# A fused attention and quantized feed-forward layer: second key block in quarters of C, scale columns spread earlier, last tile normalized on two engines

**Trace summary.** One profiled execution on the slowest core, in us unless ns is written; L12 is line 12 of the kernel. 1 busy time (PEld: TensorE's weight loads), 2 busy tenths in 40 slices (PEclk: granted clock), 3 DMA queues, 4 the chain that ended last, 5 costly groups with the idle time before them and its releaser, 6 DMA issues.

```text
span 3777.7 us, 55619 instructions; the slowest of 8 cores (3755.7 to 3777.7 us)
## 1 busy us (share of the span) xinstructions
PE 3619.5 (96%) x18157; PEld 1682.4 (45%) x18464; DVE 2387.5 (63%) x3096; ACT 1742.0 (46%) x1644; POOL 148.9 (4%) x93
## 2 busy tenths in 40 slices
PE   6999999999999999898899999999999998999998
PEld 2444444444444443444445555555554543444444
DVE  2337878787777777777666666666666545446352
ACT  2119989888888887222334333333333321001011
POOL 1210000000000000222000000000000000000000
PEclk9999999999999999999999999999999999999999
DMA  8411323111111114444545544544544427688782
GB/s 269 153 54 26 71 57 71 34 37 35 37 34 37 29 34 154 126 128 134 181 162 176 162 162 163 164 154 162 184 149 162 129 99 267 214 287 259 245 299 113
DMA packets 206515, 511.40 MB, mean 135 GB/s; under 512 B 45344, under 2 KB 144032, under 8 KB 177184
## 3 DMA queue, kind: packets, MB, share of 16 engines
q1 hardware_dynamic: 201248, 482.66, 38.5%
q0 software_dynamic: 4992, 25.17, 3.9%
HBM read 430.06 MB, written 111.28 MB: 143 GB/s over the span
## 4 chain that ended last, share of the span: by engine, by line
PE 77%; DVE 8%; issue 7%; DMA 4%; ACT 3%; DVEq 1%; POOL 0%; SPq 0%; ACTq 0%; POOLq 0%
PE pS L124 44%; PE pV L124 23%; PE pM L124 10%; ACT pring L124 2%; DVE xt L124 1%; DVE tree L124 1%; DMA hraw<-h_d 1%; DMA slab<-w2T_d 1%; DVE hraw L124 1%; DVE pring L124 1%; DVE qpre L124 1%; DVEq L122 1%; DVE q2c L124 1%; DVE lnw L124 1%; DMA stg<-wvb 0%
## 5 line engine op out<-in xcount | busy, mean ns | idle before, releaser
L124 ACT ACTIVATE pring<-pS,betaM 128x1024 bf16<-128x1024 f32 x1024 | 1097.0, 1112 | 140.4 <-PE pS L124 111.8
L124 PE MATMUL pS<-xqT,wT 128*128 128x512 bf16 x3679 | 825.9, 379 | 5.4 <-issue 0.2
L124 PE MATMUL pS<-qh,k_fm 128*128 128x512 bf16 x2018 | 603.7, 379 | 22.5 <-ACT pring L124 5.3
L124 PE MATMUL pV<-pring,v_tm 128*128 128x512 bf16 x2001 | 593.7, 379 | 3.9 <-DVE pvraw L124 0.4
L124 PEld LDWEIGHTS pS<-xqT,wT 128*128 128x128 bf16 x3776 | 364.9, 98 | 419.3 <-issue 1.0
L124 PE MATMUL pS<-slab,hq 128*128 128x512 bf16 x1936 | 425.6, 381 | 18.6 <-DVE hst L124 8.2
L124 PE MATMUL pV<-xqT,wT 128*128 128x512 bf16 x1801 | 407.9, 380 | 3.1 <-issue 0.2
L124 DVE TENSOR_TENSOR tree<-pring 128x2048 bf16<-128x2048 bf16 x256 | 310.3, 1212 | 89.8 <-ACT pring L124 84.4
L124 ACT ACTIVATE sgl<-gt,s1a 128x512 f32<-128x512 f32 x176 | 127.0, 722 | 454.8 <-DVE gt L124 454.8
L124 PE MATMUL pM<-xo,wq 128*128 128x512 bf16 x991 | 319.9, 380 | 4.3 <-DMA wq<-wqb 2.6
L124 PEld LDWEIGHTS pS<-qh,k_fm 128*128 128x128 bf16 x2048 | 183.4, 97 | 311.5 <-issue 144.4
(11 more groups left out here) (113 smaller groups left out, 3055.4 us busy)
## 6 DMA issues: line engine op xcount, KB each, us to landing
wraw<-w SPq DMA_DIRECT2D x88, 1024.0 KB, 5.4
slab<-w2T_d SPq DMA_DIRECT2D x128, 704.0 KB, 9.7
w2raw<-w SPq DMA_DIRECT2D x16, 2816.0 KB, 11.4
h_d<-hst SPq DMA_DIRECT2D x176, 256.0 KB, 5.4
hraw<-h_d SPq DMA_DIRECT2D x32, 1408.0 KB, 9.1
stg<-xb SPq DMA_DIRECT2D x32, 1024.0 KB, 6.0
w2T_d<-w2Ts SPq DMA_DIRECT2D x16, 1408.0 KB, 7.7
wq<-wqb POOLq DMA_DIRECT2D x32, 512.0 KB, 5.2
```

The source lines that it names most:

```text
L124: ins = getattr(e, meth)(*args, **kw)
```

**Starting point.**

| what | value |
|---|---|
| median of the timed runs | 3786.78 us |
| the profiled execution's own time | 3779.28 us |
| its span, slowest core | 3777.7 us |
| TensorE busy | 3619.5 us, 96% |
| VectorE, ScalarE busy | 2387.5 us (63%), 1742.0 us (46%) |
| TensorE, share of the chain that ended last | 77% |
| granted clock of the cores | 0.988 to 0.99 |

**Computes.**

```python
x = L0_attn_x                                  # (4, 4096, 2048) f32
x = _layernorm(x + _L0_attn_ref(x, wq, bq, wk, bk, wv, bv, wo, bo))
x = _layernorm(x + _L0_ffn_ref(x, w_gate_up, w_down))

# attention: 16 heads, 4 key/value heads of 128, additive mask, softmax
q = (x @ wq.T + bq); k = (x @ wk.T + bk); v = (x @ wv.T + bv)
p = softmax(q k^T * scale + tril(ones)); out = (p @ v) @ wo.T + bo
# feed-forward: 8 bit rounding per row of x, of both weights, and of h
gate, up = split(Q(x) @ Q(w_gate_up).T)        # Q(v) = round(v / s) * s,
h = silu(gate) * up                            # s = max|v| of the row / 127
y = Q(h) @ Q(w_down).T
```

**Patch.** Four parts. The four loads of small constants (key and query bias, score offsets, value bias) are issued behind the key weights and block 0 instead of ahead of them. The key products of block 1 run quarter by quarter of C over four banks, as block 0 does, with the squares, maxima and the loads of block 2 regrouped. The spreading of scale columns (x_cols) is split from the transposes (x_row): it is listed behind the first of four products of tiles 5, 9 and 13, and in step 1 instead of step 2 for the fourth. The last tile's normalization is split, 768 columns on ScalarE and 1,280 on VectorE, with one store each.

```diff
-        D(ldc, bk[:], bk_d)            # ahead of the first load of weights
-        D(ldc, bq[:], bq_d)
-        D(ldc, beta[:], beta_d)
-        n_c = D(ldc, bvb[:], ...)
 ...
             load_x(0, cc)
+        D(ldc, bk[:], bk_d)
+        D(ldc, bq[:], bq_d)
+        D(ldc, beta[:], beta_d)
+        n_c = D(ldc, bvb[:], ...)
         for cc in range(4):
             wv_t[cc] = stage(wv_d[cc], "a", ...)
 ...
+            elif o == 1:
+                bs = [(bn + i) % 6 for i in range(4)]
+                bn += 4
+                for cc in range(4):
+                    for kv in range(KV):
+                        tk[kv] = k_mm(o, kv, bs[kv], range(cc * 4, cc * 4 + 4))
+                for kv in range(KV):
+                    k_ev(o, kv, bs[kv], tk[kv])
+                    load_x(o + 1, kv)
+                k_sq(o, 0)
+                k_sq(o, 1)
+                for tt in range(4):
+                    kv_done[o] = v_mm(o, tt, bn % 6, range(NC))
+                    v_ev(o, tt, bn % 6, kv_done[o])
+                    bn += 1
 ...
+        def x_cols(k, tmp, w):
+            for j in range(4):
+                c = k * 4 + j
+                xc_t[k] = V("tensor_scalar", tmp[:, j * 128:(j + 1) * 128],
+                            onesf32[:], sx_all[:, c:c + 1], None, ALU.mult,
+                            w=[t_o, sx_t[k * 4 + 3]] + list(w) + tr_prev
+                            if j == 0 else ())
 ...
+                if ob == 0 and tt % 4 == 1 and tt > 1:
+                    x_cols(tt // 4 - 1, rows_tmp, [norm_t[NH - 1]])
                 if ob == 2:
                     if tt % 4 == 1 and tt > 1:
-                        x_row(tt // 4 - 1, rows_tmp, half(pV, 0),
-                              [norm_t[NH - 1]])
+                        x_row(tt // 4 - 1, rows_tmp, half(pV, 0))
 ...
             if s == 1:
                 x_transposes(NT - 1)
                 finish_h(0)
+                x_cols(3, hst[3], [x2_st[NT - 1]])
             if s == 2:
 ...
-                x_row(3, hst[3], half(pM, b), [x2_st[NT - 1]],
-                      [trb["ev"][b]])
+                x_row(3, hst[3], half(pM, b), [trb["ev"][b]])
 ...
+            m = 768
+            ta = A(y[:, 0:m], y[:, 0:m], AF.Identity, bias=l[:, 3:4],
+                   scale=l[:, 2:3], w=[t])
+            tv = V("tensor_scalar", y[:, m:C], y[:, m:C], l[:, 2:3],
+                   l[:, 3:4], ALU.mult, ALU.add, w=[t])
+            D(so_[tt % 4], rows[:, m:C], y[:, m:C], w=[tv])
+            y_free[tt] = D(so_[tt % 4], rows[:, 0:m], y[:, 0:m], w=[ta])
```

More of the change, by code:

```diff
@@ L331, in _build @@
                                                        [9, 8]]), 1.0, w=[t_e])
-        D(ldc, bk[:], bk_d)
-        D(ldc, bq[:], bq_d)
-        D(ldc, beta[:], beta_d)
-        n_c = D(ldc, bvb[:], bass.AP(bv_d.tensor, bv_d.offset,
-                                     [[0, 128], [1, KVD]]))
         lst = [_s(f"lst{i}") for i in range(3)]
@@ L370, in _build @@
             load_x(0, cc)
+        D(ldc, bk[:], bk_d)
+        D(ldc, bq[:], bq_d)
+        D(ldc, beta[:], beta_d)
+        n_c = D(ldc, bvb[:], bass.AP(bv_d.tensor, bv_d.offset,
+                                     [[0, 128], [1, KVD]]))
         for cc in range(4):
@@ L563, in _build @@
                 kv_done[o] = tk[3]
+            elif o == 1:
[13 more added lines that the diff above has]
+                    bn += 1
+                    if tt == 1:
+                        k_max(o, 0)
+                        k_max(o, 1)
+                        k_sq(o, 2)
+                        k_sq(o, 3)
+                    if tt == 3:
+                        k_max(o, 2)
+                        k_max(o, 3)
             else:
@@ L947, in x_transposes, with x_row @@
                 xev[tt] = t
-        def row_of(cols, dst, tmp, wcol, ps, wps):
+        t_row, sx_t, xc_t = {}, {}, {}
+        tr_prev = []
+        def x_cols(k, tmp, w):
[5 more added lines that the diff above has]
+                            if j == 0 else ())
+        def x_row(k, tmp, ps, wp=()):
+            nonlocal tr_prev
             tr = None
[L952 to L955, removed]
             for j in range(4):
@@ L958, in row_of @@
                        tmp[:, j * 128:(j + 1) * 128], idf32[:],
[L959 to L972, removed]
+                       w=[xc_t[k], n_id, pv_cp[NH - 1]] + tr_prev + list(wp)
+                       if j == 0 else (), last=(j == 3))
+            t_row[k] = V("tensor_copy", rowb[:, k * 512:(k + 1) * 512],
+                         ps[:, 0:512], w=[tr])
             tr_prev = [tr, t_row[k]]
@@ L1436, in layer_norm @@
                   l[:, 2:3], ALU.mult, ALU.mult, w=[t])
[L1437 to L1440, removed]
+            rows = out_d[tt * 128:(tt + 1) * 128, :]
+            if tt < NT - 1:
+                t = A(y[:], y[:], AF.Identity, bias=l[:, 3:4],
+                      scale=l[:, 2:3], w=[t])
+                y_free[tt] = D(so_[tt % 4], rows, y[:], w=[t])
+                return
+            m = 768
+            ta = A(y[:, 0:m], y[:, 0:m], AF.Identity, bias=l[:, 3:4],
+                   scale=l[:, 2:3], w=[t])
+            tv = V("tensor_scalar", y[:, m:C], y[:, m:C], l[:, 2:3],
+                   l[:, 3:4], ALU.mult, ALU.add, w=[t])
+            D(so_[tt % 4], rows[:, m:C], y[:, m:C], w=[tv])
+            y_free[tt] = D(so_[tt % 4], rows[:, 0:m], y[:, 0:m], w=[ta])
         ev_n = 0
```

**Effect.** New time over old: 0.9979, so close to no change.

The changed kernel takes 3777.41 us, against 3785.8 us before in the same runs: a ratio of 0.9979 with a 95% interval of 0.9969 to 0.9989, so about 8 us less (4 to 12). The forecast was 3776 us, 11 us under the kernel before.

What follows compares the result with a forecast made beforehand. The prediction took TensorE, busy 96% of the span, as the bound. Its terms, start 1, output projection 7, gate and up 2 and end 1, summed to 11 us saved, so 3776 us, with a range of 3764 to 3788.

Steps and rivals of the forecast that it cites:

- TensorE is the bound: Whole kernel: TensorE is busy 96% of the span, so the change can only take away its waits at four places.
- The start, 1 us for the constants and nothing for the quarters: Start: quarter order removes no wait; weights issued ahead of the constants save 1.7 us at most, counted as 1 us.
- four issues of 0.42 us: Start: issues spared by sending the weights ahead of the constants, 1.7 us at most.
- The output projection, 7 us: Tiles 5, 9, 13: earlier columns give up to 8 us, counted as 7 us since VectorE's other work comes 0.9 us later.
- a queue of evictions: Output projection: VectorE itself is late, with the evictions of all products queued; TensorE waits 7.93 us in tile 13.
- the two evictions with statistics: Output projection: columns listed behind the first product overtake these on VectorE, 2.8 us a place; the rest of the wait stays.
- The fourth spreading, 2 us of 7.57: Gate and up, before the fourth x_row: columns pass one step's evictions, the copy to rowb stays; 2 us of TensorE's 7.57.
- The end, 1 us: Last normalization: 2.09 us of ScalarE become two halves side by side of about 0.9 us, with one more store; 1 us.
- The way to the other side, 3791 us: Columns delay evictions and norms 0.9 us a tile, two row buffers pass it on, block 1's banks wait for value evictions; 3791 us.

**Why the prediction was right, and which of its terms was too large.**

**The main cause.** The change saves 8 us (4 to 12) of 3786 because TensorE waits less at the places that it touches. By the stages of the traces the largest part is the waits for the spread scale columns at three places of the output projection: 3.2 of 6.7 us. With only these three spreadings moved from behind the third product to behind the first, the kernel took 0.9982 of the time before (0.9969 to 0.9994). The waits for the columns, summed over the three places and averaged over eight cores, were 14.1 to 17.9 us (mean 16.0) in the four kernels that keep the columns behind the third product (the one before, and others with only other parts of the change), and 9.9 and 10.9 us in the two with columns behind the first product; the projection took 275.9 and 272.7 us in the mean of the same kernels. The other parts are the constants behind the first weights (the keys of the third block of rows start at 92.8 us in place of 94.4, in the means of four and three kernels: 1.6 us), the fourth spreading (43.5 to 42.6 us for the first steps of the gate and up products, 0.9 us) and the halved last normalization (10.4 to 9.4 us from the last product to the end, 1 us). Together they are 6.7 us, within the measured interval.

How much of the whole time the three spreadings carry inside the changed kernel is not settled. With these three alone put back behind the third product, and all else of the change kept, two executions took 3779.32 and 3772.67 us, 3776.0 in the mean, where ten of the changed kernel took 3775.8 us in the mean and ten of the kernel before 3784.6 us: no loss shows. The output projection was 3.0 us longer there, but the down products were 2.0 us shorter. So it is shown that the earlier columns shorten the output projection, and on the kernel before also the whole time; that they bring the larger part of the 8 us is not shown.

**The range tells little.** The forecast of 3776 us lies 1.4 us from the measured 3777.41, but its range, 3764 to 3788, also holds the 3785.8 us of the kernel before, so it would have held with no effect at all. Of the 11 us that it forecast about 8 came; two of its four terms were about twice too large, one was too small. So the hit does not bear out the terms, and each is judged by itself below.

**TensorE is the bound, so only its waits count: nothing speaks against it.** The 1311.0 us from step 4 of the gate and up products to the first down product were the same to 0.1 us in all seven kernels.

**The start, 1 us for the constants and nothing for the quarters: right.** Moved alone, the constants gave 92.8 us, the quarters 94.5 us against 94.1. The gain of 1.6 us, read from the means, is about the upper bound that the forecast had set, four issues of 0.42 us. The first weights are requested 1.9 us sooner (1.06 us in place of 2.93 on core 2) and cast 4.5 us sooner, more than the issues alone; of this the transfers behind them take most back; why just so much is left was not separated.

**The output projection, 7 us: twice too large, 3.2 us measured.** This is the term that was mis-sized. The path was right to a tenth of a microsecond: from the start of a tile's first eviction to the transposes 5.37 us passed with the columns behind the third product and 2.6 us with them behind the first, the two evictions with statistics that the forecast counted at 2.8 us. Its reason for VectorE being late, a queue of evictions, was not the whole one: at tile 13 of the kernel before (core 2) VectorE stood idle for 4.53 us ahead of the tile's first eviction, until GpSimd had added the bias. At tile 5 it was busy, on seven of eight cores, as the forecast had it.

```profile
1726.20 0.69 DVE L124 TENSOR_TENSOR xt<-pS,xt 128x512 f32<-128x512 f32 x1 [4.53 <-POOL xt L124]
```

What it held fixed was not fixed: when that first eviction starts. It started 0.04 us ahead of the end of TensorE's third product in the mean of the four kernels with late columns, and 0.9 us behind it in the two with early ones. The traces fit this reading: TensorE came sooner, while the eviction waited for GpSimd, which waits for the load into one of two row buffers. In tiles 9 and 13 the changed kernel's first eviction was released by GpSimd's bias add on all eight cores. So the wait at a place fell by 1.9 us (5.3 to 3.5) and not by 2.8. A part of the 5.6 us of all three came back: TensorE's other waits in this stage grew from 10.7 to 13.3 us in the means, of which 2.1 us stand ahead of the transposes of weights in the last two tiles (6.6 to 8.7 us).

Is it the loop of the two row buffers then that sets the pace, so that no more was to be had? No: with the columns ahead of the first eviction, the waits for them fell to 4.9 us and the projection to 265.8 us, at 0.9969 of the time before (0.9957 to 0.9982). The loop takes a share, and what the change leaves standing at tiles 9 and 13 is the columns' place behind an eviction that waits for GpSimd. The Trainium skill, in "PSUM — Partial Sum Buffer", section "Engine vs sequencer instructions", calls the queue of VectorE strictly first in, first out; the trace agrees, as ready columns stood behind a waiting eviction, with 3.3 us of idle time ahead of it at tile 9 in the changed kernel's mean.

**The fourth spreading, 2 us of 7.57: right in kind, 1 us measured.** The forecast said that the copy to rowb keeps its place in VectorE's order and that the products wait for it. In the kernel before TensorE waited there for the columns on all eight cores, 5.8 us in the mean. In the changed kernel it waits for them on none, but 2.5 us at the same place for a copy of transposed weights, which the forecast had not counted, and then 2.8 us for the copy to rowb; what stands behind that copy first is transposes of weights.

**The end, 1 us: right.** 2.09 us of ScalarE became 1.03 us beside 0.95 us of VectorE, and the tail is 1.0 us shorter; the second store costs nothing that shows.

**The way to the other side, 3791 us: it did not happen.** The forecast gave no sum for this time. The later evictions and norms of the three tiles stand 0.86 us later in VectorE's order, but what TensorE pays for it is at most the 2.6 us by which its other waits in the output projection grew; and TensorE did not wait at all in block 1 by quarters, on any core.

**Left open: the down products took a part back.** The change touches only their last tile, and yet they took 628.3 us in the mean of the four kernels with columns behind the third product, 629.7 and 631.0 us in the two with columns behind the first, and 632.2 us with columns ahead of the first eviction; the split of the last normalization does not sort them so well (629.0 us with the split and late columns). TensorE's waits for slabs, the weights of these products, were 1.7 us in the mean of the four kernels and 3.1 us in that of the other three. In the changed kernel single cores took from 623 to 641 us, and the two longest waited 8.6 and 7.2 us for slabs. Whether cores that come sooner get their slabs later, or this is chance of one execution each, was not tried.

**What to carry to other kernels.**

When one engine waits for a short piece of work of another, look at what stands ahead of it in that engine's order, and what that waits for: moved behind a tile's first eviction the columns shortened the stage by 3.2 us, moved ahead of it by 10 us, and the two places are a few lines apart. Count a shortened wait as less than the shortened path, since the waiting engine comes sooner and meets the next late one. A forecast of a sum that small needs several cores and several kernels: one core's waits of 21.8 us were a high sample of a mean of 16. And try a part both ways, alone on the kernel before and taken out of the changed one: here the first gave 7 us (2 to 12), and the second showed no loss in two executions.

**What the runs showed of the hardware.**

A long wait costs TensorE more than the wait. Core 2, tile 13, the products behind the transposes, in the kernel before, where TensorE had waited 7.93 us, and then in the changed one, where it had waited 1.19 us (window; us, busy time of each engine and instructions, granted clock, DMA share, GB/s):

```profile
1732.90:1736.40 3.50, 3.49 (x12) 1.45 (x12) 0.58 (x1) 0.00 (x0) 2.83 (x1) 0.71 0.64 229
```

```profile
1722.60:1726.00 3.40, 3.37 (x18) 1.60 (x18) 2.26 (x4) 0.00 (x0) 0.00 (x0) 1.00 0.63 218
```

After the wait the granted clock is 0.71 in the mean: first the lower level of 1.2 GHz, with weight loads about 0.43 us apart, then 2.4 GHz, with products 0.22 us apart. Twelve products fit where eighteen do at 1.00, so by this estimate some 1.2 us go to the clock beside the wait.

```profile
1732.91 0.15 PEld L124 LDWEIGHTS pS<-wo_s,ati 128*128 128x128 bf16 x1 [0.27 <-issue]
1733.33 0.15 PEld L124 LDWEIGHTS pS<-wo_s,ati 128*128 128x128 bf16 x1 [0.28 <-issue]
```

The Trainium skill, "TensorE: Matmul & The Clock Gate", Part 1, has these two levels and the lower one after idling; the trace agrees, with 0.71 after 7.93 us of waiting and 1.00 after 1.19 us.

VectorE is held up while GpSimd adds the bias. Core 2 of the kernel before (timelines of both engines): the same normalization of 2,048 columns, which takes 1.35 us elsewhere, takes 3.54 us when it starts during the add, and ends 1.1 us after the add does. All 185 of these normalizations that started during an add, at least 0.3 us before its end, over the eight cores of seven traces, ended 1.08 to 1.09 us after the add, whenever they had started.

```profile
1646.67 4.50 POOL L124 TENSOR_TENSOR xt<-xt,bob 128x2048 f32<-128x2048 f32 x1 [5.83 <-DMA xt<-x_own]
```

```profile
1631.88 1.35 DVE L124 TENSOR_SCALAR xt<-xt,lnst 128x2048 f32<-128x2048 f32 x1
...
1648.72 3.54 DVE L124 TENSOR_SCALAR xt<-xt,lnst 128x2048 f32<-128x2048 f32 x1
```
